# A 256-element GpSimd memset with a wait behind each pair of row fetches

## The edit

Behind each pair of fetches GpSimd writes zeros into 256 columns of `w_up0`, whose weights are not read any more, and waits on a semaphore of its own until the write is done. It does so 64 times in `gnn1` and 32 times in `combine1`.

```diff
+REST = 256
...
-def fetch_rows(pool, k, y, Y, fetched, used, tile_of, turns):
+def fetch_rows(pool, k, y, Y, fetched, used, tile_of, turns, rest, rested):
 
     for n in range(turns):
         b = n % FETCHES
...
             pool.indirect_dma_start(Y[b][f][:, :], None, y,
                                     bass.IndirectOffsetOnAxis(ap=k.seat[c][:, t:t + 1], axis=0)
                                     ).then_inc(fetched[b], 16)
+        pool.memset(rest, 0.0).then_inc(rested, 1)
+        pool.wait_ge(rested, n + 1)
 
 def combine1(nc, k, sem, y, out_tok):
...
+        rest = k.w_up0[:, 0, 0:REST]
...
-            fetch_rows(pool, k, y, Y, fetched, used, lambda s, f: (s * 2 + f, 0), STEPS_)
+            fetch_rows(pool, k, y, Y, fetched, used, lambda s, f: (s * 2 + f, 0), STEPS_, rest, rested)
...
 def gnn1(nc, k, sem, y):
...
+    rested = sem("d_rested")
...
+        rest = k.w_up0[:, 0, 0:REST]
...
                     pool.indirect_dma_start(Y[b][f][:, :], None, y,
                                             bass.IndirectOffsetOnAxis(ap=k.seat[f][:, n:n + 1], axis=0)
                                             ).then_inc(fetched[b], 16)
+                pool.memset(rest, 0.0).then_inc(rested, 1)
+                pool.wait_ge(rested, n + 1)
```

More of the change, by code:

```diff
@@ L1382, in fetch_rows @@
                                     ).then_inc(fetched[b], 16)
+        pool.memset(rest, 0.0).then_inc(rested, 1)
+        pool.wait_ge(rested, n + 1)
 def combine1(nc, k, sem, y, out_tok):
-    used, s_out = (sem(f"v_{n}") for n in "used out".split())
+    used, s_out, rested = (sem(f"v_{n}") for n in "used out rested".split())
     fetched = [sem(f"v_fetched{b}") for b in range(FETCHES)]
```

## What the kernel has to compute

```python
x = x + L0_gnn(_layernorm(x), adj, ...)      # spectral graph layer (eigenvectors of a 64 x 64 Laplacian)
x = x + L0_ffn(_layernorm(x), ...)           # mixture of 8 experts, top 2 of them for each token
x = x + L1_gnn(_layernorm(x), adj, ...)      # below
x = x + L1_ffn(_layernorm(x), ...)           # mixture of 8 experts, the best one for each token

# L1_gnn
h = relu(einsum('ts,bsh->bth', adj, x @ Wg0 + bg0))
h = relu(einsum('ts,bsh->bth', adj, h @ Wg1 + bg1))
for p in range(1, 5):                        # one LSTM for each window length p
    nw = T // p
    last = lstm_last(Wih[p-1], Whh[p-1], bih[p-1], bhh[p-1], windows(h, p))
    h = h.at[:, arange(nw) * p + (p - 1), :].set(last)
```

## Baseline

| | before |
|---|---|
| median of 3 runs | 1698.88 us (1698.76 to 1703.28) |
| the profiled execution | 1696.25 us, span 1694.5 us |
| PE busy | 1230.3 us (73%) |
| DVE busy | 838.7 us (49%) |
| ACT busy | 764.6 us (45%) |
| POOL busy | 595.4 us (35%), 1079 instructions |
| fetches of the second graph layer, L1453 | first start 793.2 us, last 967.3 us |
| fetches of the last combine, L1380 | first start 1609.4 us, last 1688.0 us |

### One profiled run, no edit

How to read it: one execution, slowest core, us unless ns; L and a number is a source line. 1 busy time by engine, 2 the same in 40 slices (tenths; PEclk the granted TensorE clock), 3 DMA queues, 4 the chain that set the end, 5 groups by cost and what they waited for, 6 DMA issues and landing times. The chain is left out here.

```text
span 1694.5 us, 27440 instructions
## 1 busy us (share of the span) xinstructions
PE 1230.3 (73%) x5977; PEld 879.6 (52%) x5978; DVE 838.7 (49%) x3397; ACT 764.6 (45%) x1922; POOL 595.4 (35%) x1079
## 2 busy tenths in 40 slices
PE   2444325397397999996787869999996994899800
PEld 1233225287287999995444434454433554798700
DVE  5777989766682222222676744444436326211122
ACT  3555535121194554542444446656545553544400
POOL 4666336000005556654777500000000000355376
PEclk9999856596599999998688889999995995799955
DMA  9300000002002222222211100000000110122233
GB/s 258 83 1 1 1 0 1 1 1 76 24 0 52 70 71 68 70 68 55 53 49 47 39 1 0 0 0 0 0 0 13 44 43 0 31 68 68 56 98 101
DMA packets 86126, 68.34 MB, mean 40 GB/s; under 512 B 11014, under 2 KB 76108, under 8 KB 86060
## 3 DMA queue, kind: packets, MB, share of 16 engines
q1 hardware_dynamic: 73068, 41.01, 8.6%
q0 software_dynamic: 12992, 26.63, 6.9%
HBM read 40.99 MB, written 26.61 MB: 40 GB/s over the span
## 5 line engine op out<-in xcount | busy, mean ns | idle before, releaser
L1251 POOL COPY g_idx<-sitter 128x1 int32 (+1 forms) x72 | 11.0, 179 | 504.6 <-POOLq L1113 488.2
L1311 ACT ACTIVATE c_H<-ps,c_b 128x256 f32<-128x256 f32 x284 | 117.3, 470 | 131.9 <-PE ps L1340 131.0
L1255 POOL DMA_INDIRECT c_Z<-z,c_idx x142 | 138.3, 974 | 81.0 <-POOLq L1253 57.5
L1665 PE MATMUL ps<-BIG,w_ihT 128*128 x364 | 156.3, 579 | 5.2 <-ACTq L1678 5.2
L1453 POOL DMA_INDIRECT d_Y<-y,seat x128 | 129.6, 1012 | 61.3 <-issue 37.2
L1355 PE MATMUL ps<-w_dn,c_H 128*128 x1136 | 139.4, 276 | 1.8 <-ACT c_H L1311 1.4
L1340 PE MATMUL ps<-c_ZT,c_w 128*128 128x256 f32 x568 | 135.7, 382 | 1.5 <-ACT c_ZT L1299 1.5
L1355 PEld LDWEIGHTS ps<-w_dn,c_H 128*128 128x128 f32 x1136 | 132.5, 192 | 4.2 <-issue 3.9
L1665 PEld LDWEIGHTS ps<-BIG,w_ihT 128*128 128x128 f32 x364 | 69.8, 192 | 86.7 <-issue 86.7
L1340 PEld LDWEIGHTS ps<-c_ZT,c_w 128*128 128x128 f32 x568 | 103.3, 192 | 13.4 <-ACT c_ZT L1299 2.1
L1673 PE MATMUL ps<-e_hs,w_hhT 128*128 128x512 f32 (+1 forms) x256 | 110.0, 572 | 0.0
(11 more groups left out here) (495 smaller groups left out, 2816.8 us busy)
## 6 DMA issues: line engine op xcount, KB each, us to landing
y<-c_ys SPq DMA_DIRECT2D x71, 128.0 KB, 1.9
z<-ZB SPq DMA_DIRECT2D x32, 256.0 KB, 2.2
y<-g_ys SPq DMA_DIRECT2D x36, 128.0 KB, 1.8
out_dram<-X SPq DMA_DIRECT2D x32, 128.0 KB, 1.9
c_Z<-z,c_idx POOLq DMA_INDIRECT x142
w_up<-in_L_ffn_W_dram SPq DMA_DIRECT2D x1, 2048.0 KB
w_dn<-in_L_ffn_W_dram SPq DMA_DIRECT2D x8, 256.0 KB
w_dn<-in_L_ffn_Wd_dram SPq DMA_DIRECT2D x8, 256.0 KB
```

Source lines behind the costliest of these rows:

```text
L1251: pool.tensor_copy(idx[h][u][:, :], k.sitter[:, ds(t * HALVES + h, 1)]).then_inc(copied, 1)
L1255: pool.indirect_dma_start(Z[u][:, h, :], None, z, bass.IndirectOffsetOnAxis(ap=idx[h][u][:, 0:1], axis=0)).then_inc(fetched[u], 16)
L1311: act.activation(H[u][:, c, :], UP[u][c // 2][:, c % 2 * SLOT_TILE:(c % 2 + 1) * SLOT_TILE], ACT.Gelu, bias=(b1[u] if w_up is not None els ...
L1665: last = pe.matmul(view(k.ps[4 * u + j], wide, lanes), k.w_ihT[:, w, :], state(i, u, s, p, wide, lanes), start=True, stop=(s == 0))
```

## On the chip

Run time went up by 1.1%.

The kernel with the change takes 1719.12 us (median of 7 runs, 1714.14 to 1719.77) against 1698.72 us before (median of 8 runs): a ratio of 1.0113, 95% interval [1.0097, 1.0128], or about 19 us slower. (The two medians lie 20.4 us apart; the ratio is taken over nine runs of the changed kernel, whose median is 1717.87 us.) The profiled span went from 1694.5 to 1715.5 us.

The account below looks back on a forecast made before the run. GpSimd's row fetches were taken to bound the last combine, the kernel's end. 1698.9 us plus 11 us there and 3 us in the second graph layer gave 1713 us, 8 times in 10 between 1707 and 1721.

Parts of the forecast that it names:

- The term of the last combine: Last combine, fetch-bound on GpSimd: each memset with its wait adds 0.36 us a pair, 31 times, 11 us in all.
- The other side: Memset and wait hide in the 0.30 us before the next fetch, graph-layer lead swallows the rest: 1700 us; within 0.3%: 0.05.
- The term of the second graph layer: Second graph layer: of 23 us added over 64 pairs most vanishes in GpSimd's lead and the waits; 3 us remain.
- The fill: Start of the second graph layer: first group 1.1 us later, from three memsets ahead of its fourth tile.
- four pairs at 12.3 us: Second graph layer: eight fetches at about 10.9 us plus four memsets make 12.3 us, so a few more waits reach VectorE.

## Looking back

### Why the prediction was right in direction and range, and wrong on the second graph layer

**The main cause.** The kernel became about 19 us slower (1719.1 against 1698.7 us) mostly because GpSimd's row fetches are the last combine, and each pair of fetches now takes a memset longer. That stage grew from 85.1 to 96.2 us. With the memsets in the last combine alone the kernel took 1707.3 us against 1697.3 us, its last stage was 96.2 us, and the graph layer stayed at 218.0 us. The 11 us of this stage are over half of the loss.

**The term of the last combine came out right, in part by luck.** It was put at 0.36 us a pair, 31 times, and 11 us in all; the stage grew by 11.1 us. The mechanism is the one that was forecast, but the parts differ. The memset was estimated at 310 ns from those of 128 columns and 1 column and took 327. For the wait 50 ns were added, and it shows no cost: the gap in front of the next fetch went from 0.30 to 0.27 us, so a clean pair grew by 0.29 us, or 9 us over 31 pairs. Two things that were not foreseen made up the rest: fetches that are now and then stretched (mean 943 to 967 ns, 1.5 us in all) and 0.5 us behind the last fetch. With 1 column in place of 256, all waits kept, the stage was 87.8 us; with 512 columns 102.6 us. The cost goes with the memset's length.

**The other side was ruled out.** The strongest way to no loss was a memset that hides in the 0.30 us in front of a fetch. The trace shows that gap still there behind the memset, at 0.27 us, and the pair at 2.79 us, not 2.50.

**The term of the second graph layer was mis-sized.** The prediction gave it 3 us: the first group 1.1 us later and a few more waits for rows. In the profile the stage grew by 7.9 us; with the memsets in this layer alone it grew by 6.0 us and the kernel by about 5 us (1701.1 against 1697.3 us). Three things are in it.

- The fill was counted for one group of four tiles. GpSimd in fact feeds VectorE directly for three groups, with 11 memsets ahead of the twelfth tile, or 3.2 us at 0.29 us each. Measured from the first fetch to the first cell update (the first multiplication of the LSTM's gates, with which the steady loop begins), the fill went from 40.7 to 43.8 us. With memsets behind the first 12 tiles alone it was the same 43.8 us; with memsets only behind the later tiles it was 40.6 us.
- Afterwards no further wait for rows reaches VectorE. The prediction had four pairs at 12.3 us, longer than the loop of 12.12 us, and so a few more waits; they took 11.2 us undisturbed and 11.6 us on average from the fifth group of tiles on, and GpSimd's lead over VectorE grew. But GpSimd's fetches and memsets now fall on VectorE's chain of 19 small operations (128x4 elements each) between the statistics of a group and its mean: some of these take 0.3 to 0.6 us in place of 0.17 us, and the chain grew from 3.04 us to between 3.14 and 3.64 us a group. The steps from cell update to mean, summed over 13 groups, grew by 2.8 us, and by as much with the memsets in this layer alone. With memsets behind tiles 12 to 63 alone, and no more waits for rows than before, the stage was 2.3 us longer. This was no step of the prediction at all.
- What is left of the 7.9 us, some 2 us, is mostly a stretch of TensorE's lower clock. The interval between the third and second last cell updates was 10.45 us in place of 8.75. For 3.4 us in it (1004.4 to 1007.8 us) the granted clock was 0.50, that is 1.2 GHz, with TensorE busy throughout; before it was 1.00 over the whole interval. This is no fixed cost of the change: with the memsets in this layer alone the interval was 8.76 us, and with memsets behind the first 12 tiles only it was 12.66 us. Why the clock falls there in one execution and not in another stays open.

**The whole and its halves.** The whole costs 19 us, the two halves run one by one 10 and 5 us, and the intervals of the runs are too wide to call the 4 us between them real. The profiled executions show where they would be. By stages the halves add 11.2 us (last combine) and 6.0 us (graph layer), and the whole adds 11.1 and 7.9 us, of which the slow interval is 1.7. The rest lies in stretches that the change doesn't touch, from the start to the graph layer and from its end to the last combine: together they took 1389.6 us with the memsets in the graph layer alone, 1390.2 us with those in the last combine alone, 1391.5 us before and 1393.5 us with the whole change.

The measured 1719.1 us lies in the forecast range of 1707 to 1721, near its upper end. The sum of 1713 fell short by 6 us, of which the graph layer was mis-sized by 4.9 us in the profile.

### What to carry to other kernels

Work added to an engine costs its full length where that engine feeds the end, and at the start of a stage until the engine has built up its lead; count the items up to the last one that the consumer really waits for, not the first group. Where the lead hides the work, look at what the operations now overlap with: added operations on one engine can slow another's short operations without one wait appearing. A wait on an engine's own last write was close to free here; the write was the price.

### What was not expected of the hardware

- More work on GpSimd was not always slower in the steady loop. From first to last cell update the graph layer took 173.9 us with no memsets, 173.5 us with 1 column and 173.5 us with 512. With 256 columns it took 178.6 us (1.7 of it the slow interval at the end), and 176.9 us in the run with memsets in this layer alone. With 512, GpSimd's period over four pairs (12.1 us) is that of the loop.
- Small VectorE operations of 128x4 elements, 0.16 to 0.17 us long, took up to 0.63 us beside GpSimd's fetches and memsets (0.71 us with the memsets in the graph layer alone), and those that reached 0.24 us all were a TENSOR_SCALAR or had one right in front. Where in a fetch they begin matters. In the eight traces all 14 TENSOR_SCALARs that began 0.57 to 0.63 us behind a fetch's start were stretched to 0.31 to 0.38 us and ended with the fetch, to within 0.02 us; those that began 0.71 us or more behind it took at most 0.24 us. Of those that began earlier, most were not stretched and some were (925.72 before, 0.24 us behind the fetch: 0.17 us; 920.50 after, 0.23 us behind it: 0.43 us), and what decides there stays open. All 20 that began within 0.10 us behind the start of a 256-column memset were stretched, to 0.25 to 0.33 us.
- A one-column memset took 115 ns here, 256 columns 327 ns and 512 columns 542 ns, a straight line of 0.83 to 0.84 ns a column. The gap in front of a fetch is 0.03 us shorter behind a memset and its wait than behind another fetch.
